# Halo attention: one unit of maxima ahead of the projection tasks of a step instead of two

**Profile.** How to read it: one execution, slowest core, us unless ns; L and a number is a source line. 1 busy time by engine, 2 the same in 40 slices (tenths; PEclk the granted TensorE clock), 3 DMA queues, 4 the chain that set the end, 5 groups by cost and what they waited for, 6 DMA issues and landing times.

```text
span 5770.8 us, 299176 instructions
## 1 busy us (share of the span) xinstructions
PE 4944.2 (86%) x125621; PEld 3465.7 (60%) x125621; DVE 3494.2 (61%) x6212; ACT 2449.4 (42%) x5048; POOL 2344.2 (41%) x2822
## 2 busy tenths in 40 slices
PE   3888888888888888888888888888888888889887
PEld 1666666666566666666566666566666665666665
DVE  3566656666565655666556666566655666556665
ACT  1444444444444444444444444444444444444443
POOL 4334334343334343444334343434343444334443
PEclk8999999999999999999999999999999999999999
DMA  6555455555555554555455555455454555555545
GB/s 208 151 157 169 139 160 166 161 158 148 160 155 173 150 160 140 170 157 168 144 149 169 158 161 154 148 158 169 147 168 143 171 158 161 150 161 167 165 145 148
DMA packets 438447, 915.17 MB, mean 159 GB/s; under 512 B 72538, under 2 KB 282402, under 8 KB 436802
## 3 DMA queue, kind: packets, MB, share of 16 engines
q1 hardware_dynamic: 336610, 587.43, 35.2%
q0 software_dynamic: 100448, 307.89, 17.4%
HBM read 573.87 MB, written 321.20 MB: 155 GB/s over the span
## 4 chain that ended last, share of the span: by engine, by line
PE 61%; DVE 12%; issue 11%; DMA 9%; SPq 3%; ACT 3%; DVEq 1%; POOL 0%; ACTq 0%; POOLq 0%
PE pvb L719 15%; PE stb L701 8%; PE mxb L680 7%; PE proj L581 7%; PE proj L611 7%; PE proj L599 7%; DVE rr L1021 6%; PE proj L629 6%; PE stb L694 5%; DMA k_mem<-knat 4%; DMA bl<-b_mem 3%; DVE nm L1013 2%; SPq L315 1%; DVE osc L1025 1%; ACT qnat L812 1%
## 5 line engine op out<-in xcount | busy, mean ns | idle before, releaser
L861 ACT ACTIVATE prob<-stb 128x512 f32<-128x512 f32 (+1 forms) x2496 | 1276.8, 562 | 1941.7 <-PE stb L701 1939.4
L1013 DVE TENSOR_REDUCE nm<-mxb 128x2 f32<-128x448 f32 x2322 | 1346.1, 615 | 528.5 <-PE mxb L680 527.7
L532 POOL TENSOR_TENSOR ostage<-osc,ostage 128x256 f32<-128x256 f32 x576 | 420.3, 732 | 2310.9 <-DVE osc L1025 2308.4
L719 PE MATMUL pvb<-prob,vt 128*32 128x64 f32 (+1 forms) x27648 | 1101.7, 244 | 199.8 <-DVE osc L1025 128.1
L719 PE MATMUL pvb<-prob,ones 128*32 128x64 f32 (+1 forms) x27648 | 1080.1, 240 | 60.9 <-issue 60.9
L1021 DVE RECIPROCAL rr<-pvb 128x256 f32<-128x256 f32 x576 | 1005.3, 1745 | 32.7 <-issue 16.9
L680 PE MATMUL mxb<-ks,qs 128*64 128x256 f16 x9288 | 790.7, 281 | 230.8 <-DVE nm L1013 143.7
L719 PEld LDWEIGHTS pvb<-prob,vt 128*32 128x32 f32 x27648 | 698.0, 112 | 406.6 <-issue 246.1
L701 PE MATMUL stb<-qs,ks 128*64 128x128 f16 (+1 forms) x19968 | 787.0, 221 | 63.6 <-issue 63.5
L701 PEld LDWEIGHTS stb<-qs,ks 128*64 128x64 f16 x19968 | 583.3, 112 | 343.4 <-issue 321.0
L719 PEld LDWEIGHTS pvb<-prob,ones 128*32 128x32 f32 x27648 | 743.3, 111 | 71.8 <-issue 70.8
(11 more groups left out here) (62 smaller groups left out, 4467.7 us busy)
## 6 DMA issues: line engine op xcount, KB each, us to landing
ks<-k_mem SPq DMA_DIRECT2D x588, 208.0 KB, 3.6
qs<-q_mem SPq DMA_DIRECT2D x582, 192.0 KB, 5.1
k_mem<-knat SPq DMA_DIRECT2D x196, 416.0 KB, 3.0
ostage<-in_x POOLq DMA_DIRECT2D x392, 192.0 KB
q_mem<-qnat SPq DMA_DIRECT2D x196, 384.0 KB, 2.7
b_mem<-qnat SPq DMA_DIRECT2D x194, 384.0 KB, 4.0
schunk<-in_x POOLq DMA_DIRECT2D x384, 192.0 KB, 4.1
out_x<-ostage POOLq DMA_DIRECT2D x384, 192.0 KB, 4.3
```

The lines of the kernel that those rows point to most:

```text
L532: nc.gpsimd.tensor_tensor(here, osc[:, w % 2], here, ALU.add).then_inc(res_done, 1)
L719: mm = nc.tensor.matmul(o, v, prob[:, g, h].rearrange("p r q -> p (r q)")[:, c0:c0 + n], start=(blk == m and m % 2 == 0 and g == 0 and kin ...
L861: nc.scalar.activation(prob[:, g, :, r0:r0 + n, :], stb[g][:].rearrange("p (h r q) -> p h r q", h=GH, r=2)[:, :, r0:r0 + n, :], ACT.Exp).t ...
L1013: nc.vector.tensor_reduce(nm[:, m // 6, 2 * g:2 * g + 2, m % 6], windows, axis=AX.XY, op=ALU.max, negate=True).then_inc(max_done, 1)
```

**Old kernel.**

| what | value |
|---|---|
| time, median of 3 runs | 5765.98 us (5764.17 to 5775.97) |
| profiled execution: its own time, span | 5772.44 us, 5770.8 us |
| TensorE matmuls busy | 4944.2 us (86%) |
| VectorE busy | 3494.2 us (61%) |
| ScalarE busy | 2449.4 us (42%) |
| GpSimd busy | 2344.2 us (41%) |
| mean granted TensorE clock | 0.972 |

**Task.**

```python
x = _drawn          # (8, 256, 96, 96) f32
g = group_norm(x)   # 32 groups
q = einsum('bchw,oc->bohw', g, q_weight)           # 8 heads of 32
k, v = einsum('bchw,oc->bohw', g, kv_weight)       # windows of 14x14 about each 8x8 block
attn = einsum('bnqd,bnkd->bnqk', q, k) * SCALE + pos_embed_rel(q, height_rel, width_rel)
out = einsum('bnqk,bnkd->bnqd', softmax(attn), v)
return x + out
```

**Patch.** In `units`, the border between the units ahead of the tasks and those behind them moves from `a + 2` to `a + 1`. Steps with two units now have one on either side of their tasks, steps 6 to 9 one ahead and two behind. Step 1 has units and no task, so its order stays. All units, tasks and waits stay, and the order of VectorE moves with that of TensorE.

```diff
 def units(s, late):
 
     ahead, a, b = MAXIMA.get(s, (0, 0, 0))
-    return [(ahead, k) for k in (range(a + 2, b) if late else range(a, min(a + 2, b)))]
+    return [(ahead, k) for k in (range(a + 1, b) if late else range(a, min(a + 1, b)))]
```

**Effect.** Change in run time: +0.81%.

The kernel after the change takes 5816.70 us (median of 7 runs, 5805.59 to 5829.13), beside 5773.14 us for the kernel before on the same chip (5763.42 to 5785.41). The ratio is 1.0081, with a 95% interval of 1.0067 to 1.0096: slower by 0.8%. That is some 44 us between the two medians and 47 us by the ratio. The two profiled executions are 41 us apart (spans of 5770.8 and 5812.2 us).

What follows compares the result with a forecast made beforehand. The prediction took TensorE to bound the kernel, with only its waits able to move: 5766 + 24 (step 10) + 17 (step 1) = 5807 us. It forecast 5806 us, 8 times in 10 between 5780 and 5832.

Steps and rivals of the forecast that it cites:

- The sign: Whole kernel: slower by over 0.2% with chance 0.76, within 0.2% 0.12, faster by over 0.2% 0.12.
- the two chains through VectorE: Later maxima on VectorE lengthen TensorE's wait for a window in step 10, 24 us, and for a maximum in step 1, 17 us.
- the sum of 41 us: Time added to the kernel: 24 us from the wait in step 10 plus 17 us from the wait in step 1.
- The chain of step 9: Step 10's window waits behind a second maximum: 0.52 us less about 0.27, net 0.25 us a row, 24 us over 96 rows.
- The chain of step 12: Step 1: unit 20 waits longer for unit 18's maximum, 0.52 less 0.27, 0.25 us in perhaps 70 rows, 17 us.
- TensorE does the same matmuls: TensorE, busy for 86% of the span, does the same matmuls after the change; only its waits can move.
- The way to the other side, 5730 us: Tasks start earlier, a quarter of 143.7 us of waits on maxima goes, chains are covered: 5730 us; faster by over 0.2%: 0.12.

**Why the prediction was right, and where it was not.**

The prediction was 5806 us, between 5780 and 5832, slower; the kernel took 5816.7 us beside 5773.1 us, a ratio of 1.0081 (1.0067 to 1.0096). The sign and the two chains through VectorE held. That the sum of 41 us came so close to the 44 us between the medians is in part luck: both chains were longer than forecast, about 56 us together, and other terms that the sum lacked (splits, clock, waits for instructions) took the difference back.

**Main cause.** The second maximum of a step moved on VectorE behind ScalarE's and VectorE's copies of the task, into two chains that TensorE waits for. With TensorE in the new order and VectorE left in the old one, the ratio was 0.9975 (0.9958 to 0.9991) instead of 1.0081: the loss comes with VectorE's order, and TensorE's new order by itself makes none. With the change left out in steps 9 and 12 alone it was 0.9990 (0.9971 to 1.0010), so nearly all of it is made in these two of the thirteen steps that each of the 96 rows of blocks is worked in: with the change in every step but 9 the ratio was 1.0031, with the whole change 1.0081, so step 12 adds 0.41 and step 9 0.50 points, each uncertain by about 0.3 (an estimate from the intervals).

**The chain of step 9, right, a little undersized.** TensorE waits in step 10 for a window that VectorE divides at the end of step 9. The prediction had the window of step 9 later by a maximum of 0.52 us less 0.27 us for the earlier Q task, 24 us in all. The maximum was 0.52 us as read (two take 1.05 us). The earlier start was smaller: a unit alone takes 0.32 us, so the Q task starts 0.21 and not 0.27 us earlier than behind a pair of 0.53 us. That makes 0.31 us, and steps 9 and 10 together took 8.12 us instead of 7.82 in the median: about 29 us in all. Step 10 alone grew by 32.0 us, with a clock that fell there or in step 11 in 10 rows (1 before). With the new order in step 9 alone the kernel was slower by 0.48% (0.24 to 0.72%).

**The chain of step 12: right as a mechanism, too small, and its agreement with step 1 is luck.** The prediction had the first unit of maxima in step 1 (unit 20) wait 0.25 us longer in some 70 rows, 17 us. Step 1 grew by 19.3 us, but not by that wait: it stands in 88 rows, before and after, and went from 111.7 to 115.3 us in all. The rest of the growth went with the clock of step 1, 0.96 in the mean before and 0.92 after. The delay itself is larger and is spread over three steps: TensorE comes to unit 20 later too, as it spends 0.12 us more in step 12 and in step 0 on the way. In rows in which the clock did not fall, steps 12, 0 and 1 together took 10.03 us in the median instead of 9.72. These 0.31 us are again the 0.52 us of a maximum less 0.21; over 88 rows they make 27 us. With the order of step 12 changed alone, or together with step 0, the sum was 10.03 us as well; with the change left out in steps 9 and 12 it was 9.72; with VectorE left in the old order, 9.51.

What the delay costs the kernel hangs on step 0, and this the prediction did not see. With the order of step 12 changed alone the kernel became faster, 0.9964 (0.9950 to 0.9979). The wait then fell into two, 33.2 us in step 0 and 73.6 us in step 1, the clock in steps 1 and 2 rose from 0.96 to 0.99, and step 2 had 21.1 us less of waits for instructions. Splitting the pair of step 0 as well put the wait back into one piece, with a clock of 0.95 in both steps, and took the gain away (1.0002, 0.9983 to 1.0022).

**"TensorE does the same matmuls", the step that failed.** The prediction let nothing but waits on VectorE move. The matmuls are the same, but their order costs: the median of steps 0, 11 and 12, whose pair is now split by a task, grew by 0.12 to 0.13 us. In step 8, which had a unit behind its tasks before, nothing was added (5.20 us in both). Of the splits of steps 10, 11, 12 and 0 only that of step 11 lengthens its row outright, by about 12 us in all. The others stand ahead of a wait and take up a part of it: with the change left out in steps 9 and 12, step 0 grew by 0.12 us and step 1 became 0.12 us shorter in the median, and the waits for the window in step 10 fell from 126.5 to 115.1 us; with VectorE left in the old order, steps 12, 0 and 1 held both of their splits and were still 0.21 us shorter together. What the split of step 2 costs, the runs do not show apart from its waits. The units use the array in 128x64 tiles, the projection tasks in others, and a split pair changes over once more. The Trainium skill, "TensorEngine Tiling (Array Packing)", section "Key Properties", has that changing the tiling mode drains TensorE. The trace agrees, with 0.12 us for one more change; no run parts this from other costs of a short group by itself.

**The clock, missed.** The prediction had no term for it. TensorE spent 395 us at 1.2 instead of 2.4 GHz, where it was 331 us before, and the clock fell behind the wait of step 1 in 34 of 96 rows (22 before). With TensorE in the new order and VectorE in the old, whose waits are shorter, it fell there in 1 row, and 289 us were spent at 1.2 GHz. With step 9 changed alone, step 11, whose own order was untouched, took 3.63 instead of 3.45 us in the mean and 3.44 us in the median in both: the clock had fallen behind the wait of step 10 in 16 rows (1 before). That is 17 us that no wait shows.

**The instructions, missed, to the other side.** Steps 2 to 5 became shorter by 72.6 us, and TensorE's waits for nothing but issue fell there by 71.6 us (238.4 to 166.8). Nine in ten of TensorE's waits of this kind end 1.24 to 1.64 us after a packet of the instruction queue landed, which is why they are taken here for waits for instructions. The queue moves 16.94 MB in 1034 packets, 16 KB each. The Trainium skill, "Runtime: NRT & Kernel Launch", section "Instruction fetch mechanics", has the refill in blocks of 16 KiB, and the cost of crossing one as mostly hidden. The size agrees; the cost does not here, if the waits are rightly read, with 269 of them over 0.3 us and 334 us in the profile before. What sets how much is given back is not settled. TensorE's order does not by itself: with that order and VectorE's old one, these waits in steps 2 to 5 were 241.1 us, when TensorE came through step 1 in 3.62 us; after the change they were 166.8 us, with 4.37 us in step 1. But time spent earlier does not always return: step 9 changed alone lengthened steps 10 and 11 by 50 us, and the waits for instructions fell by 9 us only, to 229.2. And with steps 9 and 12 left as they were they fell to 183.2 us, at a step 1 of 4.12 us. Why is open. So is the cause of the 18.4 us by which steps 6 to 9 grew.

**The way to the other side, 5730 us.** The prediction's strongest way to a faster kernel had the waits on maxima shrink by a quarter, as tasks part neighbouring units, and the chains covered. The waits fell only from 143.7 to 137.0 us, and the chains were not covered. With VectorE's order left as it was, they did fall by over a third, to 91.4 us, and the kernel was faster by 0.25%.

**What to carry to other kernels.**

When work moves behind a task on one engine, follow the engine that consumes it: ask what stands behind it in that engine's queue, and which step of the bounding engine has nothing to do while it waits for that. The order of the two engines can be chosen apart, as long as the buffers allow it: here the same TensorE order cost 0.8% with one order of VectorE and gained 0.25% with another. Where a delayed wait stands some steps behind its cause, add up all steps from the cause to the wait: here two of them took up most of the delay, and the wait itself hardly grew. Before trusting a sum of waits, count the changes between tile shapes that a new order makes, and expect a saved or an added wait to be partly returned by the supply of instructions or enlarged by the clock.

**What the runs showed of the hardware.**

- A short group of matmuls placed between two tasks of another tile shape costs 0.12 us more than as part of a pair (0.32 to 0.34 us for one by itself, 0.53 us for two).
- TensorE stands still for what look like its own instructions, mostly in stretches of many small matmuls: 269 waits over 0.3 us and 334 us in the profile before, with the end 1.24 to 1.64 us after a 16 KB packet of the instruction queue landed in nine of ten.
- The same waiting time in one piece or in two is not the same cost: 111.7 us in step 1 alone went with a fallen clock in 22 rows of step 1, 106.8 us over steps 0 and 1 (with the order of step 12 alone changed) in 5 rows of step 1. Step 2 behind them was 36.5 us shorter, 21.1 us of it in waits for instructions. When step 0 was split as well and the wait came back in one piece, the clock fell in 29 rows of step 1.
